# Expert outputs added into one row per token by the store, and a join over three engines

### Which function is being tuned?

```python
def _moe(x, gW, gb, W1, b1, W2, b2):
    xf = x.reshape(-1, d)
    gates = softmax(xf @ gW + gb, axis=-1)
    top2_scores, top2_idx = top_k(gates, 2)
    w = (one_hot(top2_idx, 8) * top2_scores[..., None]).sum(1)
    h = relu(einsum('nd,edf->enf', xf, W1) + b1[:, None, :])
    y = einsum('enf,efd->end', h, W2) + b2[:, None, :]
    return einsum('ne,end->nd', w, y)

# in the caller
x = x + tanh(g_xattn[0]) * xattn(layernorm(x), ctx)
src = layernorm(x)
z = ln(src + attention(src), ln1_g, ln1_b)
x = x + tanh(g_ffn[0]) * ln(z + _moe(z), ln2_g, ln2_b)
```

### Which lines change?

`kept` has two rows for a token: a sum and `x1`. The sum rows are zeroed by 33 stores during attention. The scattered store of a tile adds into its target (`compute_op=ALU.add`), and each one waits until the one before it has landed. Rows without a token all go to the same 128 rows behind the tokens, so VectorE no longer steps a counter for them. The join loads one row, without TensorE. VectorE takes the moments and multiplies by the gain, GpSimd takes the power for two tiles at once and adds the residual, ScalarE scales. The join's rings are deeper: 7 loads and 8 results in place of 4 and 4. The loops of the expert and join stages are written out.

```diff
-KEPT, AT_X1 = TOP + 1, TOP
+KEPT, AT_SUM, AT_X1 = 2, 0, 1
-EXPERTS = Plan(NT, 9, TR, {"A": 0, "B": 1, "D": 2}, ["A.x", "B.hT", "D.y"], {})
+EXPERTS = Plan(NT, NT, 1, {"A": 0, "B": 1, "D": 2}, ["A.x", "B.hT", "D.y"], {})
-JOIN = Plan(JT, 8, JR, {"A": 0, "B": 1}, ["A.add", "B.norm"], {})
+JL = 7
+RR = 8
+JOIN = Plan(JT, JT, 1, {"A": 0, "G": 1, "V": 1, "R": 3, "S": 4}, [...], {})
...
 # SyncE, attention, step F.shift
                         sp.dma_start(kept_rows(n, AT_X1), x1_shift[:, k, :]).then_inc(x1_stored[k], DMA)
+                        if n == 0:
+                            sp.wait_ge(rows_zeroed, 5)
+                            sp.dma_start(io["kept"][SPILL:SPILL + P, :].rearrange("n (h d) -> n h d", h=4),
+                                         zero_row[:, 0:D // 4].unsqueeze(1).to_broadcast([P, 4, D // 4])).then_inc(sums_zeroed, DMA)
+                        sp.dma_start(kept_rows(n, AT_SUM).rearrange("n (h d) -> n h d", h=4),
+                                     zero_row[0:T, 0:D // 4].unsqueeze(1).to_broadcast([T, 4, D // 4])).then_inc(sums_zeroed, DMA)
...
 # SyncE, join
-                    if t.later("A", JR):
-                        sp.wait_ge(join_added, t.item("A", 1, 1 - JR))
-                    sp.dma_start(join_in[:, k, :, :], kept[bass.ds(n * P, P), 0:TOP, :]).then_inc(join_loaded[k], DMA)
+                    if t.later("A", JL):
+                        sp.wait_ge(join_gained, n - JL + 1)
+                    sp.dma_start(join_in[:, k, :], kept[n * P:(n + 1) * P, AT_SUM, :]).then_inc(join_loaded[k], DMA)
...
 # GpSimd, experts and join
+            pool.wait_ge(sums_zeroed, (NB + 1) * DMA)
                     settled(pool, passed_pool)
+                    if t.later("D", 1):
+                        pool.wait_ge(out_stored[1 - k], t.dmas("D", k))
                     pool.indirect_dma_start(out=io["kept"], out_offset=bass.IndirectOffsetOnAxis(
-                        ap=take_back[:, k, :], axis=0), in_=tile_out[:, k, :], in_offset=None).then_inc(out_stored[k], DMA)
+                        ap=take_back[:, k, :], axis=0), in_=tile_out[:, k, :], in_offset=None,
+                        compute_op=ALU.add).then_inc(out_stored[k], DMA)
...
+                if t.active("V") and t.item("V") % 2:
+                    n, k = t.item("V"), t.slot("V", JR)
+                    pool.wait_ge(join_steady, n // 2 + 1)
+                    if t.later("V", JR):
+                        pool.wait_ge(join_scaled, n - JR + 1)
+                    pool.tensor_tensor(join_inv[:, k - 1:k + 1, :], join_moments[:, k - 1:k + 1, 1:2],
+                                       minus_half[:, :].unsqueeze(1).to_broadcast([P, 2, 1]), ALU.pow).then_inc(join_inverted, 1)
+                if t.active("R"):
+                    n, k = t.item("R"), t.slot("R", RR)
+                    pool.wait_ge(join_scaled, n + 1)
+                    pool.tensor_tensor(result[:, k, :], result[:, k, :], x1_in[:, n * D:(n + 1) * D],
+                                       ALU.add).then_inc(join_summed, 1)
...
 # ScalarE, join
+                if t.active("R"):
+                    n, k = t.item("R"), t.slot("R", RR)
+                    act.wait_ge(join_inverted, n // 2 + 1)
+                    act.wait_ge(join_gained, n + 1)
+                    if t.later("R", RR):
+                        act.wait_ge(result_stored[k], t.dmas("R", 0, depth=RR))
+                    act.activation(result[:, k, :], join_gain[:, t.slot("R", JR), :], ACT.Copy,
+                                   scale=join_inv[:, t.slot("R", JR), :]).then_inc(join_scaled, 1)
+                if t.active("S"):
+                    n, k = t.item("S"), t.slot("S", RR)
+                    act.wait_ge(join_summed, n + 1)
+                    act.dma_start(io["out"][n * P:(n + 1) * P, :], result[:, k, :]).then_inc(result_stored[k], DMA)
...
 # VectorE, experts
-                    dve.tensor_scalar(spill_row[:, :], spill_row[:, :], float(P), None, ALU.add).then_inc(spill_steps, 1)
...
 # VectorE, join, in order: stats of tile n, gain of tile n-1, aggregate of tile n, epsilon of two tiles
+                    dve.bn_stats(join_stats[:, t.slot("A"), :], join_in[:, t.slot("A", JL), :]).then_inc(join_measured, 1)
+                    dve.scalar_tensor_tensor(join_gain[:, km, :], join_in[:, t.slot("G", JL), :], join_moments[:, km, 0:1], ln2_gain[:, :],
                                              ALU.subtract, ALU.mult).then_inc(join_gained, 1)
+                    dve.bn_aggr(join_moments[:, k, :], join_stats[:, t.slot("A"), :]).then_inc(join_measured, 1)
+                    if n % 2:
+                        dve.tensor_scalar(join_moments[:, k - 1:k + 1, 1:2], join_moments[:, k - 1:k + 1, 1:2], TOP * TOP * EPS, None,
+                                          ALU.add).then_inc(join_steady, 1)
-                    dve.scalar_tensor_tensor(result[:, kB, :], join_gain[:, :], join_inv[:, kB, :], x1_in[:, bass.ds(t.item("B", D), D)],
-                                             ALU.mult, ALU.add).then_inc(result_steps, 1)
...
 # TensorE, join
-                    for i in range(TOP):
-                        mm = pe.matmul(join_bank[k][:, 0:D], ident[:, :], join_in[:, k, i, :], start=i == 0, stop=i == TOP - 1)
```

More of the change, by code:

```diff
@@ L231 @@
 TR = 6
-EXPERTS = Plan(NT, 9, TR, {"A": 0, "B": 1, "D": 2}, ["A.x", "B.hT", "D.y"], {})
+EXPERTS = Plan(NT, NT, 1, {"A": 0, "B": 1, "D": 2}, ["A.x", "B.hT", "D.y"], {})
 JT = NB * T // P
 JR = 4
-JOIN = Plan(JT, 8, JR, {"A": 0, "B": 1}, ["A.add", "B.norm"], {})
+JL = 7
+RR = 8
+JOIN = Plan(JT, JT, 1, {"A": 0, "G": 1, "V": 1, "R": 3, "S": 4}, ["A.add", "G.gain", "V.power", "R.scale", "S.store"], {})
 X1_PARTS = 4
-assert JT % X1_PARTS == 0
+assert JT % X1_PARTS == 0 and JT % 2 == 0
 def build(nc, io):
@@ L273, in build @@
         gate_b = sb("gate_b", [P, E])
+        zero_row = sb("zero_row", [P, D // 4])
         hidden_w = sb("hidden_w", [P, DC, E * F])
@@ L293, in build @@
         rows_bank, hidden_bank, output_bank = [banks[0], sums], [banks[1], banks[2]], [quad[:, i, :] for i in range(2)]
-        join_bank = [banks[0], banks[1], banks[2], sums]
         scope = ExitStack()
@@ L375, in build @@
         take_back = sb("take_back", [P, 2, 1], U32)
-        join_in = sb("join_in", [P, JR, TOP, D])
+        join_in = sb("join_in", [P, JL, D])
         x1_in = sb("x1_in", [P, JT * D])
@@ L380, in build @@
         join_inv = sb("join_inv", [P, JR, 1])
-        join_gain = sb("join_gain", [P, D])
-        result = sb("result", [P, JR, D])
+        join_gain = sb("join_gain", [P, JR, D])
+        result = sb("result", [P, RR, D])
         in_psum = [k for k in ATTENTION.repeats if k.split(".")[1] not in
@@ L411, in build @@
         x1_loaded = sem("x1_loaded")
-        join_loaded = [sem(f"join_loaded{i}") for i in range(JR)]
-        result_stored = [sem(f"result_stored{i}") for i in range(JR)]
-        join_added = sem("join_added")
+        join_loaded = [sem(f"join_loaded{i}") for i in range(JL)]
+        result_stored = [sem(f"result_stored{i}") for i in range(RR)]
         join_measured = sem("join_measured")
@@ L417, in build @@
         join_inverted = sem("join_inverted")
-        result_steps = sem("result_steps")
+        join_gained, join_scaled, join_summed = sem("join_gained"), sem("join_scaled"), sem("join_summed")
         w_loaded = {n: sem("w_loaded_" + n) for n in ("K", "Q", "V", "B", "C")}
@@ L430, in build @@
         rows_zeroed = sem("rows_zeroed")
+        sums_zeroed = sem("sums_zeroed")
         consts = sem("consts")
@@ L621, in join_turn @@
                 if t.active("A"):
-                    n, k = t.item("A"), t.slot("A", JR)
-                    if t.later("A", JR):
-                        sp.wait_ge(join_added, t.item("A", 1, 1 - JR))
-                    sp.dma_start(join_in[:, k, :, :], kept[bass.ds(n * P, P), 0:TOP, :]).then_inc(join_loaded[k], DMA)
+                    n, k = t.item("A"), t.slot("A", JL)
+                    if t.later("A", JL):
+                        sp.wait_ge(join_gained, n - JL + 1)
+                    sp.dma_start(join_in[:, k, :], kept[n * P:(n + 1) * P, AT_SUM, :]).then_inc(join_loaded[k], DMA)
             JOIN.run(sp, join_turn)
@@ L648, in _ @@
             pool.iota(tile_no[:, :], pattern=[[0, 1]], base=0, channel_multiplier=1).then_inc(consts, 1)
-            pool.iota(back_i[:, :], pattern=[[1, TOP]], base=1, channel_multiplier=KEPT).then_inc(consts, 1)
+            pool.iota(back_i[:, :], pattern=[[0, TOP]], base=1 + AT_SUM, channel_multiplier=KEPT).then_inc(consts, 1)
             pool.memset(place_of[:, :, :], 0.0).then_inc(rows_zeroed, 1)
@@ L655, in _ @@
                 pool.memset(row_max[a][:, :], 0.0).then_inc(rows_zeroed, 1)
+            pool.memset(zero_row[:, :], 0.0).then_inc(rows_zeroed, 1)
             def invert(t, s):
@@ L720, in expert_turn @@
                     k = t.slot("D")
-                    pool.wait_ge(spill_steps, t.item("D", 3, 3))
```

(52 more changed lines are left out.)

### What does the profiler show before the change?

The page is one execution under the profiler, slowest core; times in us unless marked ns, Lnnn a source line. Parts: engine busy times, 40 slices in busy tenths (PEclk is TensorE's granted clock), DMA queues, the critical chain, the costliest instruction groups (busy, mean ns, idle before and its releaser), DMA issues.

```text
span 1220.5 us, 36700 instructions
## 1 busy us (share of the span) xinstructions
PE 1146.6 (94%) x13088; PEld 864.8 (71%) x13089; DVE 816.7 (67%) x2325; ACT 700.6 (57%) x1218; POOL 267.2 (22%) x371
## 2 busy tenths in 40 slices
PE   6999999999999999999999999999747999999964
PEld 4676667777767777776777676677627999999942
DVE  5566776667777766777776765677653666666667
ACT  4677677777667777766777776676413333333300
POOL 1011122221121222112122202113221222222233
PEclk9999999999999999999999999999858999999988
DMA  6321223111111111111111011101125222222165
GB/s 154 105 64 53 76 77 117 34 41 33 34 48 43 34 34 41 34 33 45 46 34 34 26 32 39 33 18 40 47 81 185 75 69 69 69 70 73 56 207 163
DMA packets 61141, 78.27 MB, mean 64 GB/s; under 512 B 13224, under 2 KB 46120, under 8 KB 60872
## 3 DMA queue, kind: packets, MB, share of 16 engines
q1 hardware_dynamic: 47224, 53.32, 15.0%
q0 software_dynamic: 6096, 15.66, 3.9%
q10 hardware_dynamic: 7680, 7.34, 1.9%
HBM read 51.32 MB, written 24.98 MB: 63 GB/s over the span
## 4 chain that ended last, share of the span: by engine, by line
PE 89%; issue 3%; DVE 3%; DMA 1%; SPq 1%; ACT 1%; another core or an unknown queue 1%; DVEq 0%; POOL 0%; ACTq 0%; POOLq 0%
PE bank L1241 15%; PE quad L1251 11%; PE bank L1417 9%; PE quad L1429 9%; PE quad L1263 8%; PE bank L1318 7%; PE sums L1274 7%; PE bank L1362 5%; PE quad L1260 4%; PE bank L1234 3%; PE bank L1354 2%; PE bank L1274 2%; PE bank L1389 2%; PE bank L1371 1%; SPq L553 1%
## 5 line engine op out<-in xcount | busy, mean ns | idle before, releaser
L762 ACT ACTIVATE probs<-quad 125x1792 f32<-125x1792 f32 (+1 forms) x128 | 213.0, 1664 | 97.2 <-PE quad L1263 97.0
L843 ACT ACTIVATE scored_half<-quad 112x750 bf16<-112x750 f32 (+1 forms) x160 | 131.4, 821 | 70.5 <-PE quad L1251 60.5
L1000 DVE TENSOR_REDUCE row_max_A<-quad 112x2 f32<-112x750 f32 x128 | 120.2, 939 | 55.4 <-PE quad L1251 55.1
L1417 PE MATMUL bank<-tile_inT,tile_w 128*128 128x128 f32 x1008 | 124.7, 278 | 0.3 <-ACT tile_w L875 0.3
L1417 PEld LDWEIGHTS bank<-tile_inT,tile_w 128*128 128x128 f32 x1008 | 119.3, 194 | 0.8 <-ACT tile_w L875 0.7
L1429 PE MATMUL quad<-output_w,hiddenT 128*128 x504 | 119.1, 380 | 0.0
L1002 DVE TENSOR_REDUCE row_max_A<-scored_half 112x2 f32<-112x750 bf16 x128 | 118.5, 926 | 0.5 <-ACT scored_half L843 0.3
L1251 PE MATMUL quad<-kT_A,qT_A 32*112 32x375 f32 x1024 | 115.1, 519 | 1.3 <-DVE row_max_A L1000 1.1
L1168 DVE TENSOR_SCALAR hiddenT<-bank,hidden_b 128x128 f32<-128x128 f32 x252 | 70.9, 344 | 57.1 <-PE bank L1417 57.1
L1241 PE MATMUL bank<-ctxT,wxk 128*128 128x375 f32 x256 | 98.8, 509 | 7.5 <-DMA bxk<-in_bxk_dram 6.5
L724 POOL DMA_INDIRECT kept_dram<-tile_out,take_back x63 | 61.0, 968 | 186.1 <-DVE tile_out L1191 179.6
(11 more groups left out here) (209 smaller groups left out, 2044.6 us busy)
## 6 DMA issues: line engine op xcount, KB each, us to landing
ctxT<-in_ctxT_dram SPq DMA_DIRECT2D x32, 375.0 KB, 3.3
tile_in<-sent_dram SPq DMA_DIRECT2D x63, 129.0 KB
join_in<-kept_dram SPq DMA_DIRECT2D x28, 256.0 KB, 3.3
hidden_w<-in_hidden_w_dram SPq DMA_DIRECT2D x8, 512.0 KB, 4.1
output_w<-in_output_w_dram SPq DMA_DIRECT2D x8, 512.0 KB
x_in<-in_x_dram SPq DMA_DIRECT2D x32, 112.0 KB, 2.7
x_res<-in_x_dram SPq DMA_DIRECT2D x32, 112.0 KB, 2.0
kept_dram<-x_shift SPq DMA_DIRECT2D x32, 112.0 KB
```

Source lines behind the costliest of these rows:

```text
L762: act.activation(probs[0:rows, t.buffer("probs", step), :, :], quad[0:rows, :, 0:U * T], ACT.Exp, scale=SCALE).then_inc(taken[kind_of(step ...
L843: act.activation(scored_half[:, t.buffer("half", step), 0:RT // 2 * n].rearrange("t (r s) -> t r s", s=n), quad[0:T, RT // 2:RT, 0:n], ACT ...
L1000: dve.tensor_reduce(row_max["A"][:, i:P // 2:ROWS], quad[0:T, 0:RT // 2, 0:S], AX_X, ALU.max).then_inc(taken[kind], 1)
L1417: mm = pe.matmul(hidden_bank[k][:, f * P:(f + 1) * P], tile_w[:, k, c, f * P:(f + 1) * P], tile_inT[:, k, c, :], start=c == 0, stop=c == D ...
```

### How fast was the old version?

| what | value |
|---|---|
| median of three runs | 1222.98 us (1221.75 to 1224.17) |
| time of the profiled execution, its span | 1222.29 us, 1220.5 us |
| mean granted TensorE clock | 0.974 |
| busy: PE, DVE, ACT, POOL | 1146.6, 816.7, 700.6, 267.2 us |
| last expert store lands, join loads may start | 1165.24 us |
| join, VectorE: L1215 aggregate, L1217 epsilon | 170 ns, 154 ns each, 28 times |
| join, GpSimd: L735 power | 673 ns, 28 times |
| join loads, output stores | 256 KB and 128 KB a tile, 28 each |
| DMA busy share, 1170 to 1185 and 1185 to 1200 us | 0.80, 0.81 |

### Did it help?

Run time went up by 2.0%.

| | before | after |
|---|---|---|
| median | 1222.4 us (8 runs, 1221.3 to 1224.17) | 1246.41 us (8 runs, 1244.67 to 1249.03) |
| ratio to before, 95% interval | | 1.0196 (1.0184 to 1.0208) |
| span of the profiled run | 1220.5 us | 1245.3 us |
| first expert store issued | 933.4 us | 933.62 us |
| last expert store landed | 1165.24 us | 1204.35 us |

The change is slower, by 2.0%; the interval, 1.8 to 2.1%, is clear of no change. The table settles where: attention is untouched (the first store moves by 0.2 us), the expert stage loses 38.9 us, the join gains 14.3 us (from unrounded ends), and 0.2 + 38.9 - 14.3 = 24.8 us is the difference of the two spans.

A forecast was written before the change was run, and what follows sets the result against it. TensorE was to keep pacing the expert stage at 3.74 us a tile and VectorE the join; the join's 44 us for 55.3, less 0.6 us for the adding store's landing, nets about 11 us: 1212 us, between 1203 and 1238.

The forecast's parts named there:

- the landing of an adding store: Expert stage: an adding store lands after about 3.0 us, estimated from 2.41 us, costing 0.6 us at the end.
- The strongest rival: Expert stage: adding store of 4.1 us, 4.6 with issue, paces 63 tiles; about 1265 us; chance of slower overall 0.29.
- The join: From the last expert store's landing to the end: 44 us in place of 55.3.
- first data: Start of the join: first loaded data 2.6 us after the last store.
- the start of the last power: Join's tiles before the last power: 28 x 1.25 = 35 us.
- from there to the end: End of the join: last power, scale, add and store take about 6 us.
- GpSimd, at 1.08 us a tile: Join: add of 0.745 us and half of a 0.673 us power should keep GpSimd just below VectorE.
- the forecast's sum: Join: VectorE's remaining operations, 0.425 + 0.466 + 0.170 + 0.077 = 1.14 us a tile.
- the holding up: Join: VectorE and GpSimd slowing each other would only eat part of the gain; no size given.
- The 0.1 us a tile that was allowed for waits: Join: allowance on top of VectorE's 1.14 us, making 1.25 us a tile.
- the 33 stores of zeroes: Attention stage: they lie beside work bound by TensorE; no cost was put on them.

### Why was the prediction wrong?

**The main cause.** The kernel got slower because an adding store of 128 rows, issued only when the one before has landed, makes a cycle of about 4.2 us (landing 3.9 us in the median, then 0.27 us of issue), where TensorE needs only 3.74 us for a tile. Over 63 stores the expert stage grew from 231.8 to 270.7 us, 38.9 us, and this outweighed the join's gain. Both halves are needed: with plain stores still one at a time the kernel took 1211.03 us, with adding stores two under way (into two separate rows) 1209.77 us, against 1246.41 us for the two together and 1222.4 us before. Each of the two runs leaves one expert's part out of the result, so they price the stage and are no finished kernels.

**The step that failed: the landing of an adding store.** The forecast was 1212 us, about 11 us gained, and 24 us were lost. It put the landing at 3.0 us, plus 0.5 us for the issue, 3.5 us and so just under 3.74, and therefore counted the add once, as 0.6 us at the end of the stage. The landing is 3.9 us and the issue 0.27, 4.2 us in sum, so the add was paid on every tile and cost 38.9 us. Only 0.6 us had been allowed for it, worked out from a plain store's 2.41 us, though no row showed an adding one. In fact GpSimd's own part went from 0.968 to 1.555 us, and the DMA engines had 144 packets a store to move in place of 48. A margin of 0.24 us in a cycle repeated 63 times was too thin to carry a guess. With plain stores in place of the adding ones, and all else of the change still in, the time was 1211.03 us, near the forecast of 1212.

**The strongest rival was the right one, and its form was right.** It said that the stage would run at the stores' pace if landing and issue passed 3.74 us, and gave 4.6 us a cycle and 1265 us. The stores started 4.31 us apart on average ((1200.83 - 933.62) / 62), 3.70 before: 62 x 0.61 = 38 us, plus 1.1 us for the last landing (3.51 against 2.41 us). About 6 us of that came from the first two stores alone, which took 5.56 and 7.76 us in place of two periods of 3.74 (13.86 us with their issues, against 7.5). They ran beside the residual loads; that the loads stretched them was not tried. Plain stores, one at a time, landed late at the same place (4.80 and 5.55 us), but with a cycle of 2.67 us under a tile of 3.74 the chain caught up within ten stores. A chain whose cycle is longer than the tile can't catch up, so there every late landing stays in the time.

**Waiting alone is free.** With the wait for the store before put into the old kernel the time was 1224.25 us, a ratio of 1.0005 (0.9995 to 1.0015): a plain store's cycle is 2.40 + 0.27 = 2.67 us, which hides under 3.74. GpSimd did wait for a landing 21 times in that run, and it cost nothing.

**The join gained, and somewhat more than forecast.** It was to take 44 us in place of 55.3 and took 40.9: first data 2.2 us after the last store (forecast 2.6), 32.2 us to the start of the last power (forecast 35), 6.5 us from there to the end (forecast 6). But the forecast that GpSimd, at 1.08 us a tile, would keep just below VectorE's 1.14 did not hold: in the steady part two tiles take 2.35 us, of which GpSimd works 2.27. Its next power waits for a small VectorE addition that ends together with GpSimd's own add, and so GpSimd sets the pace, at 1.18 us a tile. That is read from the trace and not tried by a run; the chain that ended last passes through VectorE there.

VectorE is as full as GpSimd (31.99 against 31.39 us) because its operations are held up beside GpSimd's: its gain takes 0.46 us beside the power and 0.71 us beside the add. That its busy time, 31.99 / 28 = 1.14 us a tile, is just the forecast's sum is luck. The sum added mean durations, and records of successive VectorE instructions overlap: before the change the same way of adding gives 28 x 1.70 = 47.6 us, where VectorE was busy for 41.08. Adding them up made the term too large, and the holding up, which the forecast named only as something that could eat part of the gain, filled it again; that is a reading of the trace, too. The 0.1 us a tile that was allowed for waits on top had no row behind it.

The Trainium skill, "SBUF — State Buffer", section "Who interferes with whom", holds that VectorE and GpSimd take one shared port pair by an exclusive lock. This trace agrees in direction: the gain, which now reads both its large operands from SBUF and no longer one from PSUM, grows from 0.465 to as much as 0.717 us, while the moments' statistics with one operand stay at 0.385 to 0.427 us (0.417 to 0.432 before).

**Attention did not suffer from the 33 stores of zeroes,** as forecast: the first expert store is issued at 933.62 us against 933.4. The written-out expert loop brought and cost nothing that shows either: it is in the 1224.25 us of the old kernel with the wait.

**Why the stores had to queue.** The Trainium skill, "DMA: Bandwidth & Descriptors", section "Rules for kernel authors", says that an adding DMA reads its destination and writes it later, that another write landing in between is lost, and that one should wait for the earlier DMA's semaphore. No run here shows a lost sum; the run with two adding stores under way kept them to separate rows.

### What carries over to other kernels?

Before a transfer that was free-running is put into a chain, compare its whole cycle, issue to landing to next issue, with the period of the stage that hid it; its throughput and the bytes say nothing about that. An adding store isn't a plain store: take its landing from a run that has one, since here it was 3.9 us against 2.4 for the same bytes. Where sums must not overlap, two accumulators that alternate keep the add and take the wait out of the chain. Here the expert stage went back to 3.74 us a tile with them, the second row's zeroes included; a join that reads and adds the second row was not run, so its price is open.

### What did the runs show of the hardware that was not expected?

- The indirect store with an add makes 144 packets where the plain one makes 48, both for 128 rows of 1 KB, and occupies GpSimd for 1.555 us against 0.968.
- The adding store landed after 3.5 to 7.8 us, 3.9 in the median. The plain ones landed after 2.4 us in the median, and after 4.4 at most in the kernel before; one at a time they took up to 5.6. The longest of both kinds in the runs with one store at a time were the first two of the stage, beside the residual loads.
- An addition of a constant to 128x2 numbers on VectorE took 0.17 us the one time that no GpSimd add had begun, and 0.48 to 0.61 us the other 13 times. In the steady part it starts while GpSimd's add over 256 columns runs and ends within 0.03 us of it: even a tiny VectorE operation can be held for the rest of a GpSimd one.
